# Cross keys and values from fp32r parts in a decoder layer, with a new order of the steps

**Trace summary.** One profiled execution on the slowest core, in us unless ns is written; L12 is line 12 of the kernel. 1 busy time (PEld: TensorE's weight loads), 2 busy tenths in 40 slices (PEclk: granted clock), 3 DMA queues, 4 the chain that ended last, 5 costly groups with the idle time before them and its releaser, 6 DMA issues.

```text
span 148.7 us, 4210 instructions; the slowest of 8 cores (146.7 to 148.7 us)
## 1 busy us (share of the span) xinstructions
PE 137.1 (92%) x1476; PEld 106.6 (72%) x1476; DVE 109.2 (73%) x457; ACT 94.8 (64%) x214; POOL 65.0 (44%) x93
## 2 busy tenths in 40 slices
PE   6897999959999999999999999999999999999920
PEld 2596887848567788778788878887887877777700
DVE  1059354446878789929886789989999777898992
ACT  3028949933589999998979488985788725102000
POOL 8408149766698599949064400004030111220401
PEclk9999999986999999999999999999999999999995
DMA  4899980000166131000000000000000001001011
GB/s 88 212 255 267 183 234 4 0 4 2 33 247 201 50 99 44 4 0 4 0 0 7 0 7 0 0 4 0 4 2 0 4 0 31 0 4 31 2 31 31
DMA packets 4020, 7.78 MB, mean 52 GB/s; under 512 B 576, under 2 KB 2480, under 8 KB 4000
## 3 DMA queue, kind: packets, MB, share of 16 engines
q1 hardware_dynamic: 4000, 7.51, 19.0%
HBM read 7.05 MB, written 0.46 MB: 51 GB/s over the span
## 4 chain that ended last, share of the span: by engine, by line
PE 79%; issue 9%; DMA 3%; DVE 3%; POOL 2%; SPq 1%; POOLq 0%; DVEq 0%
PE bank L386 24%; PE bank L555 15%; PE bank L568 8%; PE bank L544 8%; PE bank L393 7%; PE bank L470 4%; DMA wq<-in_w_queries_dram 3%; PE bank L458 3%; PE bank L481 3%; PE bank L374 2%; PE bank L380 2%; PE bank L447 2%; PE bank L438 1%; DVE acc L1035 1%; POOL rstd L1127 1%
## 5 line engine op out<-in xcount | busy, mean ns | idle before, releaser
L758 ACT ACTIVATE probs_x<-probs_x,nmax_x 112x375 f32<-112x375 f32 x64 | 35.4, 605 | 1.0 <-DVE nmax_x L948 0.9
L948 DVE CUSTOM_DVE_ANT_0 probs_x<-bank,distance_sb 112x375 f32<-112x375 f32 x64 | 31.8, 544 | 4.3 <-PE bank L544 3.8
L555 PE MATMUL bank<-eye_sb,probs_x 112*128 112x112 f32 (+1 forms) x192 | 27.8, 268 | 0.0
L1127 POOL TENSOR_TENSOR rstd<-veps,minus_half 112x1 f32<-112x1 f32 x12 | 6.6, 551 | 45.2 <-DVE veps L916 45.2
L675 ACT ACTIVATE probsT_x<-bank 128x448 f32<-128x448 f32 (+1 forms) x35 | 18.9, 544 | 11.5 <-PE bank L555 11.4
L555 PEld LDWEIGHTS bank<-eye_sb,probs_x 112*128 112x128 f32 (+1 forms) x192 | 22.0, 155 | 4.9 <-issue 3.0
L1144 POOL TENSOR_TENSOR probs_s<-probs_s,nmax_s 112x448 f32<-112x448 f32 x16 | 14.6, 933 | 12.3 <-DVE nmax_s L886 12.3
L886 DVE CUSTOM_DVE_ANT_0 probs_s<-bank,causal_sb 112x112 f32<-112x112 f32 x64 | 12.9, 269 | 6.8 <-PE bank L458 6.8
L393 PE MATMUL bank<-wexp_hi,x2T_lo 128*112 128x512 f32 x32 | 13.6, 424 | 0.0
L393 PE MATMUL bank<-wexp_lo,x2T_hi 128*112 128x512 f32 x32 | 12.6, 394 | 0.0
L386 PE MATMUL bank<-xwkv,ctxT 128*128 128x256 f32 (+1 forms) x48 | 12.6, 384 | 0.0
(11 more groups left out here) (120 smaller groups left out, 280.4 us busy)
## 6 DMA issues: line engine op xcount, KB each, us to landing
w_stage<-in_w_staged_dram SPq DMA_DIRECT2D x4, 512.0 KB, 4.6
ctxT<-in_ctx_turned_dram SPq DMA_DIRECT2D x4, 375.0 KB, 5.2
w_outs_sb<-in_w_outs_dram SPq DMA_DIRECT2D x1, 768.0 KB, 9.3
xwkv<-in_w_kv_dram SPq DMA_DIRECT2D x1, 512.0 KB, 7.2
x_in<-in_x_dram SPq DMA_DIRECT2D x4, 112.0 KB, 11.4
out_dram<-y SPq DMA_DIRECT2D x4, 112.0 KB, 1.8
wq<-in_w_queries_dram SPq DMA_DIRECT2D x1, 256.0 KB, 5.1
wku<-in_w_keys_dram SPq DMA_DIRECT2D x2, 128.0 KB, 5.1
```

The lines of the kernel that those rows point to most:

```text
L555: mm = pe.transpose(dst[0:kn, r * T:(r + 1) * T], probs_x[quad % 3][:, r, k0:k0 + kn], eye_f[0:T, 0:T])
L758: nc.scalar.activation(probs_x[quad % 3][:, r, :], probs_x[quad % 3][:, r, :], ACT.Exp, bias=nmax_x[:, quad % 3, r:r + 1], scale=-1.0).the ...
L948: nc.vector.tensor_tensor_reduce(out=probs_x[quad % 3][:, r, :], in0=held["sx", b, j, r][0:T, 0:KEYS], in1=distance_sb[:], scale=-SLOPES[h ...
```

**Old kernel.**

| what | value |
|---|---|
| time, median of 3 runs | 151.19 us (lowest 150.69) |
| the profiled execution: its time, and the span of its slowest core | 150.49 us, 148.7 us |
| spans of the 8 cores | 146.7 to 148.7 us |
| busy PE, DVE, ACT, POOL | 137.1, 109.2, 94.8, 65.0 us |
| share of PE in the chain that ended last | 79% (line 386, the fp32 products, 24%) |
| 112x256 norm step on DVE (line 921), 8 of type x | 5.3 us busy, mean 662 ns |
| 112x256 norm step on DVE (line 921), 4 of type y | 1.6 us busy, mean 410 ns |
| 128x375 keys on ACT (line 740) | 571 ns |
| 128x1024 rounded to fp32r on ACT (line 672) | 1058 ns |
| 112x256 scalar_tensor_tensor on DVE (line 1035) | 480 ns |
| readouts `probsT` of DVE (18, lines 958 and 895) | 618 to 624 ns each |

**Computes.**

```python
# cross-attention, x: (32, 112, 256), ctx: (32, 375, 256)
q = query @ Wq + bq
kvp = kv @ Wkv + bkv
k, v = jnp.split(kvp, 2, axis=-1)
...
scores = jnp.einsum('bhqd,bhkd->bhqk', q, k) * scale + bias[None]
attn = jax.nn.softmax(scores, axis=-1)
out = jnp.einsum('bhqk,bhkd->bhqd', attn, v)
return out @ Wo + bo
...
x = _layernorm(x + self_attention(x))
x = _layernorm(x + cross_attention(x, ctx_1024))
x = _layernorm(x + experts(x))
def _layernorm(x, axis=-1, eps=1e-05):
    m = jnp.mean(x, axis=axis, keepdims=True)
    v = jnp.var(x, axis=axis, keepdims=True)
    return (x - m) / jnp.sqrt(v + eps)
```

**Patch.**

- `keys_cross` and `values_cross` on TensorE use `split_products`: six fp32r instructions for each result in place of four fp32 ones. Keys get 376 columns instead of 375.
- The weights of keys and values are loaded into the second staging buffer and split once: high part on ScalarE (`kv_hi`), low part on VectorE (`kv_rest`). The context of each sequence is loaded into one buffer and split: high on ScalarE (`ctx_hi`), low on GpSimd (`ctx_rest`).
- The key parts: ScalarE writes the high part straight from PSUM, and VectorE the low part from PSUM (`keys_parts`); before, GpSimd made both from a copy. The high part of the queries moves from GpSimd to ScalarE (`queries_hi`).
- The last step of all three norms is a scalar_tensor_tensor with the inverse deviation as a broadcast tensor, instead of a tensor_scalar with two scalars.
- All engines' step lists, the bank table and the letters that say who reads out the turned probabilities ("a" ScalarE, "v" VectorE) are new. Some buffers share memory with earlier ones.

The diff, without the bank table and cut to the first lines of each step list:

```diff
-TAKEN_SELF = "avaaaaaavaavvvaa"
-TAKEN_CROSS = "aaaaaaavaaavaavavavaaavaavvaavvaavavaavaaaaaaaaa"
+TAKEN_SELF = "vvvvaaavvaaavaaa"
+TAKEN_CROSS = "aaavavavvvvavvvaavaaavvaaavvvaaaaaaaavaaaaaaaaaa"
...
-        xwkv = sb("xwkv", [P, HALF, 2 * C])
+        xwkv = split("xwkv", [P, HALF, 2 * C])
...
-        probs_s = [sb(f"probs_s{r}", [T, QCOLS]) for r in range(STRIPS)]
+        with ExitStack() as early:
+            probs_s = [early.enter_context(nc.sbuf_tensor(f"probs_s{r}", [T, QCOLS], F32)) for r in range(STRIPS)]
+        x2T = [split(f"x2T{p}", [P, HALF, T]) for p in range(2)]
+        acc = [sb(f"acc{k}", [T, C]) for k in range(2)]
+        y3 = sb("y3", [T, C])
+        sb("spare", [T, STRIPS * QCOLS - 2 * 2 * HALF * T - 3 * C])
...
-        ctxT = [sb(f"ctxT{p}", [P, HALF, KEYS]) for p in range(2)]
+        ctx_sb = sb("ctx_sb", [P, HALF, EVEN_KEYS])
+        ctxT = split("ctxT", [P, HALF, EVEN_KEYS])
-        k_x = sb("k_x", [P, HALF, EVEN_KEYS])
...
-                const("kv", xwkv[:], w_kv)
+                const("kv", w_stage[1][:], w_kv)
...
+                if k == 1:
+                    sp.wait_ge(s["kv_lo"], 1)
...
-                since(sp, s["kx_mm"], (b - 1) * HALF)
-                since(sp, s["vx_mm"], (b - 1) * NC)
-                sp.dma_start(ctxT[b % 2][:], ctx_turned[b]).then_inc(ctx_loaded[b % 2], 16)
+                since(sp, s["ctxT_lo"], b)
+                sp.dma_start(ctx_sb[:, :, 0:KEYS], ctx_turned[b]).then_inc(ctx_loaded, 16)
...
             def keys_cross(b, m):
-                if m == 0:
-                    if b == 0:
-                        awaited(pe, "kv")
-                    pe.wait_ge(ctx_loaded[b % 2], (b // 2 + 1) * 16)
-                dst = take(("kx", b, m), s["kx_sb"], b * HALF + m + 1)
-                contracted(dst[:, 0:KEYS], lambda g: xwkv[:, g, m * P:(m + 1) * P], lambda g: ctxT[b % 2][:, g, :])\
-                    .then_inc(s["kx_mm"], 1)
+                if b + m == 0:
+                    pe.wait_ge(s["kv_lo"], 1)
+                pe.wait_ge(s["ctxT_lo"], b + 1)
+                dst = take(("kx", b, m), s["kx_parts"], b * HALF + m + 1)
+                split_products(dst[:, 0:EVEN_KEYS], lambda t, g: xwkv[t][:, g, m * P:(m + 1) * P],
+                               lambda t, g: ctxT[t][:, g, :]).then_inc(s["kx_mm"], 1)
...
             def values_cross(b, c):
                 k0, kn = CHUNKS[c]
-                if c == 0:
-                    if b == 0:
-                        awaited(pe, "kv")
-                    pe.wait_ge(ctx_loaded[b % 2], (b // 2 + 1) * 16)
+                if b + c == 0:
+                    pe.wait_ge(s["kv_lo"], 1)
+                pe.wait_ge(s["ctxT_lo"], b + 1)
                 dst = take(("vx", b, c), s["vx_sb"], b * NC + c + 1)
-                contracted(dst[0:kn, 0:C], lambda g: ctxT[b % 2][:, g, k0:k0 + kn], lambda g: xwkv[:, g, C:2 * C])\
-                    .then_inc(s["vx_mm"], 1)
+                split_products(dst[0:kn, 0:C], lambda t, g: ctxT[t][:, g, k0:k0 + kn],
+                               lambda t, g: xwkv[t][:, g, C:2 * C]).then_inc(s["vx_mm"], 1)
...
             for step, *at in (
                 (latent, 0), (fill, 3), (queries_self, 0), (keys_self, 0), (queries_self, 1), (latent, 1),
-                (scores_self, 0), (values_self, 0), (keys_self, 1), (latent, 2), (queries_self, 2),
-                (turned_self, 0, 0), (keys_self, 2), (turned_self, 0, 1), (values_cross, 0, 0),
-                (turned_self, 0, 2), (values_cross, 0, 1), (turned_self, 0, 3), (scores_self, 1),
-                (weighted_self, 0), (values_cross, 0, 2), (out_self_turned, 0), (values_self, 1),
-                (keys_cross, 0, 0), (att_self_turned, 0), (values_self, 2), (turned_self, 1, 0),
-                (values_cross, 1, 0), (out_self, 0), (turned_self, 1, 1), (values_cross, 1, 1),
...
+                (scores_self, 0), (values_self, 0), (latent, 2), (keys_self, 1), (queries_self, 2), (keys_self, 2),
+                (values_self, 1), (turned_self, 0, 0), (turned_self, 0, 1), (turned_self, 0, 2),
+                (turned_self, 0, 3), (scores_self, 1), (weighted_self, 0), (values_self, 2), (values_cross, 0, 0),
+                (out_self_turned, 0), (values_cross, 0, 1), (keys_cross, 0, 0), (att_self_turned, 0),
+                (turned_self, 1, 0), (values_cross, 0, 2), (turned_self, 1, 1), (out_self, 0), (keys_cross, 0, 1),
+                (turned_self, 1, 2), (turned_self, 1, 3), (scores_self, 2), (weighted_self, 1), (values_self, 3),
+                (x1_turned, 0), (out_self_turned, 1), (queries_cross, 0), (att_self_turned, 1),
+                (turned_self, 2, 0), (out_self, 1), (turned_self, 2, 1), (values_cross, 1, 0), (keys_cross, 1, 0),
...
             def keys_cross(b, g):
-                if g == 0:
-                    if b == 0:
-                        awaited(act, "columns")
-                        act.wait_ge(s["filled"], 5)
-                since(act, s["kx_parts"], (b - 1) * HALF + g + 1)
+                if b + g == 0:
+                    awaited(act, "columns")
+                since(act, s["scores_x_mm"], (b - 1) * HEADS)
                 act.wait_ge(s["kx_mm"], b * HALF + g + 1)
-                nc.scalar.activation(k_x[:, g, 0:KEYS], held["kx", b, g][:, 0:KEYS], ACT.Identity,
+                nc.scalar.activation(k_parts[b % 2][0][:, g, :], held["kx", b, g][:, 0:EVEN_KEYS], ACT.Identity,
                                      bias=xbk_col[:, g:g + 1]).then_inc(s["kx_sb"], 1)
+
+            def queries_hi(b):
+                act.wait_ge(s["qx_sb"], b + 1)
+                since(act, s["scores_x_mm"], (b - 1) * HEADS)
+                copied(q_parts[b % 2][0][:], q_x[:]).then_inc(s["qx_hi"], 1)
+
+            def ctx_hi(b):
+                act.wait_ge(ctx_loaded, (b + 1) * 16)
+                if b == 0:
+                    act.wait_ge(s["filled"], 5)
+                since(act, s["kx_mm"], b * HALF)
+                since(act, s["vx_mm"], b * NC)
+                copied(ctxT[0][:], ctx_sb[:]).then_inc(s["ctxT_hi"], 1)
+
+            def kv_hi():
+                awaited(act, "kv")
+                copied(xwkv[0][:], w_stage[1][:]).then_inc(s["kv_hi"], 1)
...
+                act.wait_ge(s["turned_s_mm"], nb * STRIPS)
...
-                (latent, 0), (keys_self, 0), (latent, 1), (values_self, 0), (keys_self, 1), (latent, 2),
-                (exps_self, 0, 0), (exps_self, 0, 1), (exps_self, 0, 2), (take_self, 0, 0), (keys_self, 2),
-                (exps_self, 0, 3), (values_cross, 0, 0), (take_self, 0, 2), (values_cross, 0, 1),
-                (take_self, 0, 3), (out_self, 0), (values_cross, 0, 2), (exps_self, 1, 0), (values_self, 1),
-                (exps_self, 1, 1), (exps_self, 1, 2), (att_self_turned, 0), (values_self, 2), (take_self, 1, 0),
-                (exps_self, 1, 3), (keys_cross, 0, 0), (values_cross, 1, 0), (weights, 0), (take_self, 1, 1),
-                (values_cross, 1, 1), (take_self, 1, 2), (values_cross, 1, 2), (take_self, 1, 3), (x1_turned, 0),
...
+                (latent, 0), (keys_self, 0), (latent, 1), (values_self, 0), (ctx_hi, 0), (latent, 2),
+                (keys_self, 1), (exps_self, 0, 0), (keys_self, 2), (exps_self, 0, 1), (exps_self, 0, 2),
+                (exps_self, 0, 3), (values_self, 1), (kv_hi,), (out_self, 0), (values_self, 2),
+                (values_cross, 0, 0), (exps_self, 1, 0), (values_cross, 0, 1), (exps_self, 1, 1),
+                (keys_cross, 0, 0), (att_self_turned, 0), (take_self, 1, 0), (values_cross, 0, 2),
+                (take_self, 1, 1), (exps_self, 1, 2), (exps_self, 1, 3), (weights, 0), (take_self, 1, 2),
+                (keys_cross, 0, 1), (ctx_hi, 1), (out_self, 1), (values_self, 3), (x1_turned, 0),
+                (exps_self, 2, 0), (att_self_turned, 1), (exps_self, 2, 1), (queries_hi, 0), (take_self, 2, 1),
+                (values_cross, 1, 0), (exps_self, 2, 2), (keys_cross, 1, 0), (exps_self, 2, 3), (take_self, 2, 2),
...
+            def keys_parts(b, g):
+
+                dve.wait_ge(s["kx_sb"], b * HALF + g + 1)
+                nc.vector.scalar_tensor_tensor(out=k_parts[b % 2][1][:, g, :], in0=held["kx", b, g][:, 0:EVEN_KEYS],
+                                               scalar=xbk_col[:, g:g + 1], in1=k_parts[b % 2][0][:, g, :].bitcast(F32),
+                                               op0=ALU.add, op1=ALU.subtract).then_inc(s["kx_parts"], 1)
...
             def layernorm(n, dst, y, b):
                 dve.wait_ge(s[f"rstd{n}"], b + 1)
-                return nc.vector.tensor_scalar(dst[:], y[:], mv[n - 1][:, 0:1], rstd[n - 1][:, 0:1],
-                                               ALU.subtract, ALU.mult)
+                return nc.vector.scalar_tensor_tensor(out=dst[:], in0=y[:], scalar=mv[n - 1][:, 0:1],
+                                                      in1=rstd[n - 1][:, 0:1].broadcast_to([T, C]),
+                                                      op0=ALU.subtract, op1=ALU.mult)
...
```

(189 more changed lines are left out.)

110 lines of the change are left out of this document (4 added, 106 removed), and 62 rows, old and new, of the table BANKS.

**Forecast.** The prediction took TensorE as the bound, hardly ever free from about 20 to 127 us. Its terms, 3.7 + 3.3 - 1.5 - 1.0 = 4.5 us less, took 151.2 to 146.7 us, range 142.5 to 150.0.

**After the run.** New time over old: 0.9867, so faster.

The changed kernel takes 149.08 us (median; 148.69 to 149.71) against 151.44 us before in the same comparisons: ratio 0.9867, 95% interval 0.9837 to 0.9897, so 2.0 us or 1.3% less. Forecast were 146.7 us and 4.5 us less.

The account below looks back on a forecast made before the run.

Parts of the forecast that it names:

- cheaper products: Cross keys and values on TensorE: 8 keys results from 1.28 to 1.03 us, 12 values results from 0.87 to 0.73, saving 3.7 us.
- a stall that would go: At one norm step beside a GpSimd instruction: 1.62 us of idle TensorE and 1.7 us from a lower clock, about 3.3 us returned.
- new waits: Charges against the gains: 1.5 us of TensorE idle time early, and 1 us because VectorE and ScalarE get more work.
- that the broadcast form of the norm would end the stall: At the norm's last step: the broadcast form would not be held up by GpSimd, returning about 3.3 us.
- an "if": The condition on the 3.3 us: if the broadcast form of the norm step isn't held up by GpSimd.
- The charge of 1.5 us for the first 20 us: Until about 20 us: values products now need split weights, made after the first exponentials, so TensorE idles 1.5 us.

**Why the prediction was wrong.**

The forecast added two gains, 3.7 us from cheaper products and 3.3 us from a stall that would go, and took off 2.5 us for new waits: 4.5 us less. Measured were 2.0 us less: 149.08 us, inside the range of 142.5 to 150.0 us. The 3.7 us came, the 3.3 us did not, and the rest of the change cost 1.3 to 1.8 us.

**The step that failed: that the broadcast form of the norm would end the stall.** The first norm step took 2.43 us before and 2.21 us after, beside a GpSimd subtraction of 2.35 and 2.37 us; elsewhere the two forms take 0.41 and 0.48 us. With the old form put back into the changed kernel the step took 2.08 us and the ratio to the kernel before was 0.9853, beside 0.9867 with the new form. With the GpSimd subtraction moved away from the norm, and nothing else changed, the old form took 0.41 us in the kernel before and the new one 0.47 us in the changed kernel: what ran beside the step held it, not its form. The Trainium skill, "SBUF — State Buffer", section "Who interferes with whom", says that VectorE and GpSimd share a port pair, that VectorE contends for it both when it reads two inputs from SBUF beside a GpSimd instruction that reads SBUF and when it runs a one-input operation such as tensor_scalar in a two-port mode, and that whoever comes second is blocked to the end. Read by that rule, a broadcast tensor in SBUF only exchanges one reason for the other. The trace agrees that the second is blocked to the end: the norm starts after the GpSimd step and ends 0.15 us after it in the old form, 0.27 us after it in the new one. That each form has the reason that the rule gives it is not shown.

**What the stall was worth.** The forecast asked for 3.3 us, from 1.62 us of idle TensorE and a granted clock of 0.83 behind it. Moving the GpSimd step one place back in the kernel before, and changing nothing else, gave 147.37 us, ratio 0.9794: 3.1 us. The size was right, and the forecast made it hang on an "if" that it did not price; the change did not touch the cause. By the medians of a die's cores it is 147.1 - 144.9 = 2.2 us. The difference lies in two cores of the kernel before that showed the clock dip and ended at 148.7 and 148.6 us, later than the rest (146.7 to 147.5 us); the time is that of the slowest core. In the changed kernel no core had a dip between 30 and 40 us, though the stall was there.

**The main cause of the measured gain is the cheaper products.** Six fp32r instructions take 1.03 us for keys and 0.73 us for values, where four fp32 ones took 1.28 and 0.87 us: 3.7 us, as forecast. With fp32 products put back and all else of the change kept, the kernel took 152.26 us in one execution, 1.8 us more than the kernel before and 4.2 us more than the changed kernel with the old norm on the same chip (1.3 and 3.2 us by the cores' median spans). So the products account for all of the gain and more.

**The rest of the change costs 1.3 to 1.8 us, where 2.5 us were charged for waits, and the loss is not in the waits.** The charge of 1.5 us for the first 20 us was put in the wrong place: on seven of the eight cores TensorE has the second sequence's self scores at 17.8 to 18.9 us instead of 19.0 to 19.5 us, without the two values results that stood before them, and its waits before them, those for the first loads left out, are 0.5 to 0.9 us instead of 1.0 us (of the eighth core, the slowest, see the end). The waits of TensorE in the slowest core, before and then after (who waited for whom, us in total, times, longest):

```profile
PE bank L374 <- issue: 1.6, 1, 1.6
PE bank L402 <- DVE x1T L843: 1.4, 1, 1.4
PE bank L470 <- issue: 1.0, 1, 1.0
PE bank L386 <- DMA wq<-in_w_queries_dram: 0.7, 1, 0.7
```

```profile
PE bank L390 <- DMA wq<-in_w_queries_dram: 1.8, 1, 1.8
PE bank L406 <- DVE x1T L862: 1.4, 1, 1.4
PE bank L378 <- DVE nmax_s L912: 1.2, 1, 1.2
PE bank L474 <- ACT probs_s L712: 0.5, 1, 0.5
PE bank L390 <- ACT attT_s L685: 0.4, 1, 0.4
PE bank L474 <- DVE k_x_lo L899: 0.2, 1, 0.2
```

Between 30 and 40 us VectorE is busy for 9.62 of 10 us, and TensorE waits there for VectorE's lowering (1.2 us), a ScalarE readout (0.4 us) and VectorE's key part (0.2 us): 1.8 us, where the kernel before has the 1.6 us of the stall. The 1.2 us go when the GpSimd step is moved away from the norm. Without the first load the waits are 3.7 us in all, before 4.0 us, so they don't show the loss. It shows in what the profile counts as TensorE's busy time: with fp32 products put back, and so with the same products as before, TensorE is busy for 137.5 us instead of 136.2 us (medians of the cores of one die). What in the new order, the bank table or the copies lengthens it is not shown; the ends of matmuls are modelled, so short waits may hide in it.

**What stays open.** With the GpSimd step moved in both kernels the changed one takes 0.9808 and the other 0.9794 of the time before, so without the stall the intervals show no gain of the change at all, though its cores end 1.3 and 0.8 us earlier by the medians of a die (143.6 and 144.1 against 144.9 us; the second with a lower clock for some microseconds). VectorE's new low parts eat only a part of the products' saving: cutting 4.1 us of them gave 0.5 and 0.6 us by the medians of the two dies and 0.9 us by a single time, of the 1.3 to 1.8 us that the rest of the change costs. ScalarE's new copies (8 of 0.59 to 0.85 us and one of 1.06 us), the five more readouts on VectorE, the bank table and the orders were not tried one by one.

**What to carry to other kernels.**

When an instruction takes five times its usual time, look at what runs beside it on the other engines before its form is rewritten: here the time was in the neighbour, and a swap of two steps on GpSimd gave 3.1 us where a rewritten norm gave nothing. A gain that rests on an "if" in a forecast should be priced at its chance. A saving on the bounding engine is to be read against what the rest of the same change costs: 3.7 us saved in the products came with 1.3 to 1.8 us lost, and that loss stood in what the profile counts as TensorE's busy time, not in the waits that it lists.
